# A three-layer field-interaction kernel: q in four PSUM banks, chunk 0 rolled between v and q, loads reordered over the queues

**Trace summary.** How to read it: one execution, slowest core, us unless ns; L and a number is a source line. 1 busy time by engine, 2 the same in 40 slices (tenths; PEclk the granted TensorE clock), 3 DMA queues, 4 the chain that set the end, 5 groups by cost and what they waited for, 6 DMA issues and landing times.

```text
span 263.4 us, 4143 instructions
## 1 busy us (share of the span) xinstructions
PE 249.1 (95%) x1318; PEld 204.2 (78%) x1318; DVE 203.7 (77%) x221; ACT 214.6 (81%) x239; POOL 231.1 (88%) x129
## 2 busy tenths in 40 slices
PE   0869999899999999999999999999999999999995
PEld 0837678688888888888888888888888888888885
DVE  0157587888887888898887888788987888888892
ACT  0369897988889988998899888998899888788762
POOL 6368899999979998999989998999989998777880
PEclk9986999999999999999999999999999999999999
DMA  5998993688978978685768677685665576600000
GB/s 137 180 217 210 206 236 90 139 196 197 227 178 202 234 169 201 159 192 127 168 149 202 139 179 160 158 191 129 157 158 118 130 169 151 159 0 2 0 0 0
DMA packets 30431, 39.61 MB, mean 150 GB/s; under 512 B 21440, under 2 KB 21904, under 8 KB 30416
## 3 DMA queue, kind: packets, MB, share of 16 engines
q1 hardware_dynamic: 29424, 38.95, 64.5%
q10 hardware_dynamic: 768, 0.46, 0.8%
q0 software_dynamic: 224, 0.01, 0.1%
HBM read 5.85 MB, written 0.00 MB: 22 GB/s over the span
## 4 chain that ended last, share of the span: by engine, by line
PE 84%; DMA 4%; ACT 3%; POOL 3%; issue 2%; DVE 2%; ACTq 1%; DVEq 0%; SPq 0%
PE acc L723 21%; PE acc L724 21%; PE acc L727 20%; PE sums L626 10%; PE acc L718 5%; PE acc L717 5%; DMA v_w<-W_out 3%; POOL z_lo L303 1%; PE acc L651 1%; PE sums L662 1%; DMA stack<-parts 1%; DVE z L514 1%; ACT sums L380 1%; POOL parts L291 1%; ACT z_hi L379 1%
## 5 line engine op out<-in xcount | busy, mean ns | idle before, releaser
L303 POOL TENSOR_TENSOR z_lo<-z,z_hi 128x1024 fp32r<-128x1024 f32 x64 | 154.0, 2410 | 16.0 <-ACT z_hi L386 13.0
L519 DVE TENSOR_TENSOR z_lo<-sums,z_hi 128x1024 fp32r<-128x1024 f32 x64 | 78.1, 1220 | 32.6 <-ACT sums L380 32.6
L723 PE MATMUL acc<-z_hi,w_hi 128*128 128x512 f32 x256 | 100.3, 392 | 0.4 <-DVE w_lo L567 0.4
L724 PE MATMUL acc<-z_hi,w_lo 128*128 128x512 f32 x256 | 100.0, 391 | 0.0
L379 ACT ACTIVATE z_hi<-sums 128x1024 fp32r<-128x1024 f32 x62 | 63.7, 1028 | 26.7 <-DVE z L514 26.6
L514 DVE TENSOR_TENSOR z<-sums,x_rep 128x1024 f32<-128x1024 f32 x64 | 77.9, 1217 | 7.9 <-PE sums L626 4.5
L727 PE MATMUL acc<-z_lo,w_hi 128*128 128x512 f32 x256 | 79.1, 389 | 0.0
L380 ACT ACTIVATE sums<-sums 128x1024 f32<-128x1024 f32 x62 | 63.4, 1022 | 0.0
L723 PEld LDWEIGHTS acc<-z_hi,w_hi 128*128 128x128 f32 x256 | 48.5, 189 | 10.8 <-DVE w_lo L567 0.7
L724 PEld LDWEIGHTS acc<-z_hi,w_lo 128*128 128x128 f32 x256 | 48.3, 189 | 10.0
L727 PEld LDWEIGHTS acc<-z_lo,w_hi 128*128 128x128 f32 x256 | 48.0, 188 | 10.0
(11 more groups left out here) (92 smaller groups left out, 131.1 us busy)
## 6 DMA issues: line engine op xcount, KB each, us to landing
x_rep<-x_all SPq DMA_DIRECT2D x128, 128.0 KB, 2.3
stack<-parts SPq DMA_DIRECT2D x128, 128.0 KB, 2.3
x_all<-x SPq DMA_DIRECT2D x7, 512.0 KB, 3.9
x_all<-W SPq DMA_DIRECT2D x4, 256.0 KB, 6.0
x_all<-x SPq DMA_DIRECT2D x1, 384.0 KB, 8.9
z<-W ACTq DMA_DIRECT2D x1, 256.0 KB, 7.1
x_all<-x SPq DMA_DIRECT2D x1, 128.0 KB, 8.3
rolls_f<-rolls_in ACTq DMA_DIRECT2D x2, 64.0 KB, 7.6
```

The lines of the kernel that those rows point to most:

```text
L303: nc.gpsimd.tensor_tensor(z_lo[:, s, t, :], z[:, s, t - AC, :], z_hi[:, s, t, :].bitcast(F32), ALU.subtract).then_inc(LO[t], 1)
L519: nc.vector.tensor_tensor(z_lo[:, s, t, :], flat(sums[:, t, :, :]), z_hi[:, s, t, :].bitcast(F32), ALU.subtract).then_inc(LO[t], 1)
L723: nc.tensor.matmul(out(h), w_hi[:, t, :], cut, start=start, stop=False)
L724: nc.tensor.matmul(out(h), w_lo[:, t, :], cut, start=False, stop=False)
```

**Old kernel.**

| | us |
|---|---|
| median of 3 runs | 264.16 (263.25 to 265.65) |
| the profiled execution: time | 265.44 |
| the profiled execution: span | 263.4 |
| TensorE (PE) busy | 249.1 (95%) |
| weight load (PEld) busy | 204.2 (78%) |
| VectorE (DVE) busy | 203.7 (77%) |
| ScalarE (ACT) busy | 214.6 (81%) |
| GpSimd (POOL) busy | 231.1 (88%) |
| HBM read | 5.85 MB |

**Task.**

```python
def _cin_layer(W, b, xk, x0):
    return jnp.einsum('ohm,bhd,bmd->bod', W, xk, x0) + b[None, :, None]
h1 = _cin_layer(W1, b1, x0, x0)
h2 = _cin_layer(W2, b2, h1, x0)
h3 = _cin_layer(W3, b3, h2, x0)
stacked = jnp.concatenate([h1, h2, h3], axis=1)
pooled = stacked.sum(axis=2)
return pooled @ W_out + b_out
```

**Patch.** W3's and W2's halves, the first copies of x (now read from DRAM into `x_rep`, 128 KB four times) and W1 are spread over the SP and ACT queues in a new order, and W_out's part for q goes to the GpSimd queue. q goes to the four banks of `acc`, so that `sums` is free for chunk 0's rolls between v and q. Seven matmuls on zeros (`stay_busy`) stand between q and the turns. GpSimd's split of x stands behind `sym`. Chunk 0's stack part (`lows`) is added in chunk 1, chunk 4's rolls read `x_rep`, two of GpSimd's `ad_high` go to VectorE and its first rounding of x to ScalarE.

```diff
+        low_bank = (1, 0, 3, 2)
...
+        def first_rep(queue, k):
+            queue.dma_start(x_rep[FIELDS * k:FIELDS * (k + 1), 0, :].rearrange("p (j d) -> p j d", d=EMB),
+                            x_dram[0][0:FIELDS]).then_inc(rep_in[0], 16)
...
-            w3_dram, w2_dram = W3.rearrange("o h m -> o (h m)"), W2.rearrange("o h m -> o (h m)")
-            for half, some in enumerate((up, down)):
-                sp.dma_start(w3_sb[some, :], w3_dram[:, half * MM:(half + 1) * MM]).then_inc(w3_in[half], 16)
-            for half, some in enumerate((up, down)):
-                sp.dma_start(w2_sb[some, :], w2_dram[:, half * MM:(half + 1) * MM]).then_inc(w2_in[half], 16)
-            for some, landed in ((slice(0, FIELDS), first_x_in), (slice(FIELDS, P), x0_in)):
-                sp.dma_start(x_cols(0).rearrange("p (j d) -> p j d", d=EMB)[some], x_dram[0][some]).then_inc(landed, 16)
-            sp.wait_ge(first_x_in, 16)
-            rep(0, 0)
-            load_x(1, x_in)
+            sp.dma_start(w3_col[up, :], W_out[2 * UNITS:3 * UNITS, :]).then_inc(w3_col_in, 16)
+            sp.dma_start(w3_sb[up, :], w3_dram[:, 0:MM]).then_inc(w3_in[0], 16)
+            for k in range(QUADS // 2):
+                first_rep(sp, k)
+            sp.dma_start(w2_sb[up, :], w2_dram[:, 0:MM]).then_inc(w2_in[0], 16)
+            sp.dma_start(w1_sb.rearrange("p r c -> p (r c)"), W1.rearrange("o h m -> o (h m)")).then_inc(w1_in, 16)
+            sp.dma_start(rolls_f[up, 0:2 * P], rolls_in[up, 0:2 * P]).then_inc(rolls_in_sb, 16)
             sp.wait_ge(x0_in, 16)
             sp.nop(nofuse=True)
             rep(0, 1)
+            load_x(1, x_in)
             sp.dma_start(turns[:, EXCESS_C:, :].rearrange("p t c -> p (t c)"), turns_in[:, P:]).then_inc(excess_in, 16)
             rep(0, 2)
-            stack_kinds(0, 0, 0)
-            stack_kinds(0, 2, 0)
             rep(0, 3)
-            stack_kinds(0, 1, 0)
-            stack_kinds(0, 3, 0)
+            stack_kinds(0, 2, 0, True)
+            for g in (0, 1, 3):
+                stack_kinds(0, g, 0, False)
...
+            for some in (up, down):
+                pool.dma_start(v_w2[some, WIDE:WIDE + 1], W_out[UNITS:2 * UNITS, :]).then_inc(w2_col_in, 16)
...
-            pool.wait_ge(first_x_in, 16)
+            pool.wait_ge(g_copied, 2)
+            pool.wait_ge(g_copied_low, 2)
+            nc.gpsimd.tensor_copy(rows[down, FIELDS:WIDE, 0:WIDE], rows[down, 0:HALF, 0:WIDE]).then_inc(long_g, 1)
+            pool.wait_ge(sym_done, 6)
+            low_of(0, 0, AC)
             pool.wait_ge(x0_in, 16)
             nc.gpsimd.tensor_copy(parts[:, 0, 0, :].bitcast(F32R), x_cols(0)).then_inc(x0_hi_done, 1)
             pool.wait_ge(x0_hi_done, 1)
             nc.gpsimd.tensor_tensor(parts[:, 0, 1, :].bitcast(F32R), x_cols(0), parts[:, 0, 0, :],
                                     ALU.subtract).then_inc(x_lo_done, 1)
-            pool.wait_ge(x_lo_done, 1)
-            pool.wait_ge(g_copied, 2)
-            pool.wait_ge(g_copied_low, 2)
-            nc.gpsimd.tensor_copy(rows[down, FIELDS:WIDE, 0:WIDE], rows[down, 0:HALF, 0:WIDE]).then_inc(long_g, 1)
-            pool.wait_ge(long_g, 1)
-            pool.wait_ge(sym_done, 6)
+            low_of(0, 0, AD)
             sq_low(0, 0)
-            pool.wait_ge(x_in, 16)
-            nc.gpsimd.tensor_copy(parts[:, 1, 0, :].bitcast(F32R), x_cols(1)).then_inc(x_hi_done, 1)
-            low_of(0, 0, AC)
-            low_of(0, 0, AD)
-            x_low(1, 1)
...
-                    ad_high(n, s, first and g == 0)
+                    if not (first and g < 2):
+                        ad_high(n, s)
                     low_of(n, s, AD)
-                    if first and g == 1:
-                        sq_low(1, 1)
+                    if first and g < 2:
+                        (x_low, sq_low)[g](1, 1)
...
-            for some in (up, down):
-                act.dma_start(w3_col[some, :], W_out[2 * UNITS:3 * UNITS, :]).then_inc(w3_col_in, 16)
-            act.dma_start(w1_sb.rearrange("p r c -> p (r c)"), W1.rearrange("o h m -> o (h m)")).then_inc(w1_in, 16)
-            for some in (up, down):
-                act.dma_start(v_w2[some, WIDE:WIDE + 1], W_out[UNITS:2 * UNITS, :]).then_inc(w2_col_in, 16)
+            act.dma_start(w3_col[down, :], W_out[2 * UNITS:3 * UNITS, :]).then_inc(w3_col_in, 16)
+            act.dma_start(w3_sb[down, :], w3_dram[:, MM:2 * MM]).then_inc(w3_in[1], 16)
             act.dma_start(rolls_f[:, 2 * P:], rolls_in[:, 2 * P:]).then_inc(first_rolls_in, 16)
+            for k in range(QUADS // 2, QUADS):
+                first_rep(act, k)
+            act.dma_start(w2_sb[down, :], w2_dram[:, MM:2 * MM]).then_inc(w2_in[1], 16)
             act.dma_start(turns[:, MIX, :], turns_in[:, 0:P]).then_inc(mix_in, 16)
-            act.dma_start(rolls_f[up, 0:2 * P], rolls_in[up, 0:2 * P]).then_inc(rolls_in_sb, 16)
+            act.dma_start(x_cols(0).rearrange("p (j d) -> p j d", d=EMB), x_dram[0]).then_inc(x0_in, 16)
...
-            act.wait_ge(first_x_in, 16)
-            act.wait_ge(x0_in, 16)
-            square_high(0, 0)
+            act.wait_ge(v_copied, 4)
+            act.wait_ge(v_copied_low, 4)
+            nc.scalar.activation(v_rep[:], v_w2[up, 0:FIELDS].unsqueeze(1).to_broadcast((UNITS, QUADS, FIELDS)), ACT.Copy
+                                 ).then_inc(v_whole, 1)
+            act.wait_ge(d_rolled, 1)
+            nc.scalar.activation(z_hi[:, 0, DD, :], flat(sums[:, DD, :, :]), ACT.Square).then_inc(dd_hi, 1)
...
-            square_full(0, 0)
             q_weights(0)
+            q_weights(1)
             act.wait_ge(mix_in, 16)
             nc.scalar.activation(turns[:, MIX_HALF, :], turns[:, MIX, :], ACT.Copy, scale=0.5).then_inc(half_ready, 1)
-            for bank in range(1, G_BANKS):
-                q_weights(bank)
-            act.wait_ge(c_rolled, 1)
-            nc.scalar.activation(z_hi[:, 0, CC, :], flat(sums[:, CC, :, :]), ACT.Square).then_inc(cc_hi, 1)
+            q_weights(2)
+            q_weights(3)
+            ac_high(0, 0, True)
             act.wait_ge(first_turned, 1)
             nc.scalar.activation(w_hi[:, CC, :], acc[:, 3, 0:P], ACT.Copy).then_inc(first_hi, 1)
-            act.wait_ge(d_rolled, 1)
-            nc.scalar.activation(z_hi[:, 0, DD, :], flat(sums[:, DD, :, :]), ACT.Square).then_inc(dd_hi, 1)
-            act.wait_ge(ac_done, 1)
+            nc.scalar.activation(z_hi[:, 0, CC, :], flat(sums[:, CC, :, :]), ACT.Square).then_inc(cc_hi, 1)
             nc.scalar.activation(flat(sums[:, CC, :, :]), flat(sums[:, CC, :, :]), ACT.Square).then_inc(cc_full, 1)
-            ac_high(0, 0, True)
+            act.wait_ge(rest_turned, 1)
+            nc.scalar.activation(flat(w_hi[:, DD:, :]), acc[:, 2, P:], ACT.Copy).then_inc(rest_hi, 1)
+            act.wait_ge(ad_done, 1)
+            nc.scalar.activation(flat(sums[:, DD, :, :]), flat(sums[:, DD, :, :]), ACT.Square).then_inc(dd_full, 1)
+            nc.scalar.activation(z_hi[:, 0, AD, :], z[:, 0, 1, :], ACT.Copy).then_inc(first_ad_hi, 1)
+            act.wait_ge(x0_in, 16)
+            square_high(0, 0)
+            square_full(0, 0)
...
+            product(0, 0, 0, 0, AC, True)
             some = slice(UNITS + FIELDS, P)
-            for bank in range(G_BANKS):
-                dve.wait_ge(g_done, bank + 1)
+            for step in range(G_BANKS):
+                bank = low_bank[step]
+                dve.wait_ge(g_done, step + 1)
                 nc.vector.tensor_copy(rows[some, G_FIELDS * bank:G_FIELDS * (bank + 1), 0:WIDE],
-                                      g_psum_low[some, bank, :, 0:WIDE]).then_inc(g_copied_low, 1)
+                                      g_psum[some, bank, :, 0:WIDE]).then_inc(g_copied_low, 1)
                 nc.vector.tensor_copy(low[some, 0:2, G_FIELDS * bank:G_FIELDS * (bank + 1)],
-                                      g_psum_low[some, bank, :, WIDE].unsqueeze(1).to_broadcast((FIELDS, 2, G_FIELDS))
+                                      g_psum[some, bank, :, WIDE].unsqueeze(1).to_broadcast((FIELDS, 2, G_FIELDS))
...
+            dve.wait_ge(first_hi, 1)
+            nc.vector.tensor_tensor(w_lo[:, CC, :], acc[:, 3, 0:P], w_hi[:, CC, :].bitcast(F32), ALU.subtract).then_inc(first_ready, 1)
...
-            dve.wait_ge(cc_hi, 1)
-            product(0, 0, 0, 0, AC, True)
-            dve.wait_ge(first_hi, 1)
-            nc.vector.tensor_tensor(w_lo[:, CC, :], acc[:, 3, 0:P], w_hi[:, CC, :].bitcast(F32), ALU.subtract).then_inc(first_ready, 1)
-            dve.wait_ge(rest_turned, 1)
-            nc.vector.tensor_copy(flat(w_hi[:, DD:, :]), acc[:, 2, P:]).then_inc(rest_hi, 1)
+            dve.wait_ge(dd_hi, 1)
+            product(0, 0, 0, 0, AD, True)
             dve.wait_ge(rest_hi, 1)
             nc.vector.tensor_tensor(flat(w_lo[:, DD:, :]), acc[:, 2, P:], flat(w_hi[:, DD:, :]).bitcast(F32),
                                     ALU.subtract).then_inc(rest_ready, 1)
             square_low(0, 0, CC)
```

(194 more changed lines are left out.)

21 lines of the change are left out of this document (9 added, 12 removed).

**Outcome.** The kernel now needs 4.3% more time.

The changed kernel took 276.28 us (median of 4 runs, 275.6 to 276.77) against 263.88 us before (4 runs, 263.25 to 265.65): ratio 1.0433, 95% interval 1.0382 to 1.0485, so it is slower by 4.3% (the two medians alone differ by 4.7%). The profiled execution has a span of 275.0 us against 263.4.

A forecast was written before the change was run, and what follows sets the result against it. TensorE, busy 60.00 us of 60, was taken to bound the chunks. The terms -1.7 -1.4 -1.0 -0.8 +1.2 +0.4 gave -3.3 us, so 260.8 us, 8 times in 10 between 258.0 and 263.8.

The forecast's parts named there:

- The symmetric sum was to start near 16.0 us: Set-up, VectorE: with GpSimd's split of x moved back, the sum starts near 16.0 us instead of 17.74: -1.7 us.
- a late q: Set-up: 512 KB of x ahead of W2, worth 2.9 us, may delay q and drop the clock; time about 265 us.
- From the sum to the first chunk matmul 3.2 us instead of 4.64: Ahead of chunk 0: rolls and product made before q, leaving sum, turns and one split of weights: -1.4 us.
- The filler matmuls hold the clock: TensorE ahead of the chunks: fillers keep up the clock, which was 0.59 after a 2.47 us idle: about -1 us.
- Chunk 1 was to wait for remainders and for chunk 2's stack: Chunk 1: GpSimd splits x after the weights, so remainders and chunk 2's stack come late: +1.2 us.
- chunk 0 for the second to fourth weights: Start of the chunks: the second to fourth weights cost a wait: +0.4 us.
- Rolling chunk 4 from x was to remove the 0.77 us wait for the stack: Chunk 4's rolls: made from x, they no longer wait 0.77 us for the stack: -0.8 us.
- the 4.1 us forecast for the front: Ahead of the chunks: earlier sum -1.7, shorter way from sum to first chunk matmul -1.4, held clock -1.0 us.

**Why the prediction was wrong.**

The prediction was 260.8 us, faster by 3.3 us; measured was 276.28, slower by 12.4. The main cause of the measured outcome is the new order of work around chunks 0 to 4: it puts waits ahead of matmuls that do not need them yet, and a chunk's rolls close to the matmuls that need what is made of them, so that TensorE, the engine that bounds the kernel, stands still in chunks 1, 2 and 4 (8.40 us of waits, before 1.23) and runs at the low clock behind two of these waits. From the first chunk matmul to the last it takes 248.58 us against 238.51. With the set-up kept and the chunks put back in their old order, this is 239.97 us and the kernel takes 267.16 us: 9.1 of the 12.4 us are gone.

- **The symmetric sum was to start near 16.0 us, once the split of x is moved back (-1.7 us).** It failed. VectorE no longer waits for GpSimd's copy, but q itself came later: the last of the copies of x landed 8.82 us after its issue, chunk 0's rolls began at 12.35 us and took 2.09 us, and q began at 14.44 us instead of 11.38. The sum started at 19.41 us, later than the 17.74 of before. The prediction had placed the rolls in the gap between v and q without asking when their x lands. An early x alone would not have mended it: in the profiled executions of two other kernels with this set-up (one with the chunks in the old order, one with both repairs: chunk 1's waits moved and chunk 4 rolled from the stack) x landed in time and q began at 12.84 and 12.69 us, but TensorE stood still inside q for 1.26 and 1.65 us, and the sum started at 18.98 and 19.21 us. What held it there the profile doesn't show. The prediction named a late q as its strongest risk, but priced it as cancelling the whole gain, and expected the low clock ahead of the chunks with it, which did not come here (1.00 from 16 to 24 us).
- **From the sum to the first chunk matmul 3.2 us instead of 4.64 (-1.4 us).** Right: 22.50 - 19.41 = 3.09 us.
- **The filler matmuls hold the clock (-1.0 us).** As forecast in the profiled execution: the granted clock was 1.00 from 16 to 24 us, where it was 0.59, and the first chunk matmul took 0.48 us instead of 0.80. That the fillers are the cause is not shown, as no run left them out, and they did not always hold it: with both repairs made, in the execution with the stop of 1.65 us inside q, the clock was 0.50 from 20 to 24 us and the first chunk matmul took 0.77. The shorter way from the sum (-1.55 us) and the later sum (+1.67) cancel: the chunks start at 22.50 us, before at 22.38, and the clock's gain lies inside them.
- **Chunk 1 was to wait for remainders and for chunk 2's stack (+1.2 us), chunk 0 for the second to fourth weights (+0.4 us).** This is the step that decided the result. The wait for `w_lo` is 0.24 us. In chunk 1 TensorE waited 4.20 us, for neither of the two named: the waits for the roll matrices and for `low_lo` stand ahead of the whole chunk in TensorE's order, and what they wait for stands last in ScalarE's and VectorE's. Behind it the clock fell to 0.50 and ten matmuls took 4.40 us instead of some 2.3. With the wait for the roll matrices moved behind chunk 1's matmuls, `low_lo` made earlier on VectorE and nothing else changed, the kernel took 271.85 us; then waits of 0.77 and 0.73 us for the stack appeared, of the kind that the prediction had named. The prediction looked for the data that would be late, and not at which waits stood ahead of work that did not need them. Before, four matmuls of chunk 0's stack part, the AC and DD remainders and chunk 1's DD rolls lay between chunk 1's CC rolls and chunk 1; the change left only the turns and AD.
- **Rolling chunk 4 from x was to remove the 0.77 us wait for the stack (-0.8 us).** The wait went, and a dearer one came. Both rolls now stand in the middle of chunk 3; the chain from them through product, square and remainder ends 1.60 us after TensorE has run out of work, and a low clock can follow. Put into the kernel before alone, this part raised 264.88 us to 267.54; taken out of the changed kernel alone, it lowered 276.28 to 273.56.
- **The sum.** Of the 4.1 us forecast for the front only the clock's 0.9 us came, inside the stream; with it counted, the chunks cost 10.07 us more. Another 1.4 us of the span lies behind the last matmul, at the landing of y: 2.8 us after its issue, before 1.4. It was 1.4 in the kernel before with chunk 4 rolled from x, and 2.3 to 2.7 in each kernel with the new set-up. Why is open; nothing was tried on it.

Not tried: chunk 2's three waits (2.36 us) by themselves, and the new set-up with W2 ahead of x. With chunk 1's waits moved and chunk 4 rolled from the stack again, the kernel took 268.51 us, 1.4 us more than with the whole old order, so what is left of the new order costs about that much net (an estimate; the two were measured beside runs of the kernel before of 264.61 and 264.88 us).

**What to carry to other kernels.**

When an operation is moved on the bounding engine, measure the distance, in that engine's own work, between what feeds a chain on the other engines and the first instruction that needs its end; with chunk 4's rolls moved alone, product, square and remainder needed some 5.7 us, and the move left 4.1. On an engine that works in order, a wait belongs right ahead of the instruction that needs it, and what it waits for belongs ahead of work with slack on its own engine. A stall on TensorE can be dearer than its length: here 4.20 us of waiting, with the 2.1 us of low clock behind it, cost 6.3.

**What the runs showed of the hardware.**

A VectorE operation beside a GpSimd pass can be held up for as long as that pass lasts. The rounding of AD on VectorE started at 30.88 us and ended at 32.85, and GpSimd's pass beside it ended at 32.29 (29.93 + 2.36); in the kernel with chunk 1's waits moved it started at 32.73 and took 2.83 us, to 35.56, with GpSimd's pass from 32.60 to 35.01. It ended 0.56 and 0.55 us after that pass. The two symmetric sums took 1.10 us beside an idle GpSimd and 2.29 (from 18.98 us) beside a pass that ran from 17.97 to 20.33. Each time the pass had started first. By the Trainium skill, SBUF — State Buffer, section "Who interferes with whom", VectorE and GpSimd share one pair of ports, and a copy in a two-port mode or an operation with two SBUF inputs is blocked by a GpSimd instruction that reads SBUF, until that ends. Both cases agree with it, though no row shows in which mode the copy ran.

How long a wait must be to lower the clock was not one number. The 4.20 us wait was followed by a clock of 0.50. A wait of 1.60 us ahead of chunk 5's rolls was followed by 0.62 (68 to 71 us) in the changed kernel, and by 1.00 in two other profiled executions: that of the kernel before with chunk 4 rolled from x (57 to 120 us) and that of the changed kernel with chunk 1's waits moved (60 to 68 us). The Trainium skill, TensorE: Matmul & The Clock Gate, section "HAM oscillation — how this bites in real kernels", tells of work behind a wait that starts at the low clock; chunk 1 agrees, and the three waits of 1.60 us show that the same wait may or may not be followed by it.
